# A feed-forward tile in every slot from 3 to 10 in the third and fifth stages of a four-layer sequence kernel

## The chip, the cores and the metric

One Trainium2 chip, all 8 cores. Each core works through its own 4 of the 32 sequences, and no core waits for another. The metric is device time in microseconds of the slowest core; times of a kernel are medians over runs.

## What is computed

The input is 32 sequences of 256 tokens with 256 features, and a condition vector of 64 numbers for each sequence. Four layers follow one another:

```python
x = layernorm(x) * w + b, shifted by tanh(cond @ lin_w.T + lin_b), again * w + b
x = x + alpha(cond) * attention(gamma * rmsnorm(x) + beta)          # 16 heads of 16
x = x + falpha(cond) * ((silu(h @ gate_w.T) * (h @ hidden_w.T)) @ out_w.T + out_b)
x = x + relu(x @ Wd(cond).T + bd) @ Wu(cond).T + bu                 # weights made from cond
h = rmsnorm(x) * (1 + cond @ norm_w.T)
x = x + act_quant(val * gelu(gate)) @ weight_quant(down_w).T        # val, gate = h @ up_w.T
```

In the third line `h` is the scaled rmsnorm of `x`, with 1024 hidden features. Matrix products of full precision are made of three products of high and low parts of both operands. `act_quant` rounds each token's 1024 values to at most 127 steps in each direction.

## The kernel before

The program is a software pipeline of seven `iteration`s, i from -1 to 5. The text counts them as stages, so the third is i = 1 and the fifth is i = 3. In iteration i a core prepares sequence i+1 (`front`), makes the attention of sequence i (`pairs`), the feed-forward layer of sequence i-1 (`ffn`) and the quantised end of sequence i-2 (`tail`). In the third stage there is a front, pairs and ffn, and no tail; in the fifth there is no front, but pairs, ffn and a tail (`TAIL_IN_PART = 3`, so sequence c = 1).

Each engine has its own program, written by hand in its order and tied to the others by semaphores: `block.tensor`, `block.scalar`, `block.vector`, `block.gpsimd` and `block.sync`. The first part of an iteration is a loop over slots 3 to 11. In a slot TensorE makes, for one pair of heads each, the scores whose maximum is to be found (`scores`, L488), a turn of keys and queries (`pair_in`, L476), a turn of the shifted queries (`pair_shift`, L503), scores laid out by key (`key_scores`, L519) and in some slots the product with the values (`values`, L535).

Among these stands a feed-forward tile: `hidden_tile(b, pairs, tail, f)` makes 128 of the 1024 hidden features, gate and hidden, as 12 products (L450) into bank M0 or M1 (`tile_bank`). ScalarE makes `th` from it (tanh, L1117), VectorE `gp` and `hf` (L1597, L1603), ScalarE `hh`, the high part (L1054), and GpSimd `hl`, the low part (`hidden_lo`, L1829), one slot later. Which tile stands in which slot is a table:

```python
TILE_AT = {3: 0, 4: 1, 5: 2, 7: 3, 8: 4, 9: 5, 10: 6, 11: 7}
```

After the slots `hidden_down` multiplies `hh` and `hl` with the outgoing weights into bank TB (L439), tiles 0 to 5 first, then tile 6, the last product with values, and tile 7.

Other work stands in the same slots. In the third stage, weights of the last layer are cut into high and low parts: ScalarE makes `wup_hi` in slots 8 to 11, GpSimd `wup_lo` (`up_low`, L1794) one piece after each of slots 9 to 11's `hl`, and five pieces behind the last `hl`; VectorE makes `wout_lo` in two halves in slots 9 and 10 (`out_low`, L1358), which the outgoing products need. GpSimd also adds the base to the made weights `hyp` (L1847) in slot 10, and VectorE and GpSimd normalise the next sequence in slots 6 and 7. In the fifth stage VectorE scales (`scaled_up`, L1480) and cuts (`quantise`, L1489) the second 128 tokens of the tail's sequence in slot 5; TensorE turns the result after the slots.

TensorE waits in `scores(i, p)` for the maximum (`maximum`, L1404) of the pair before, since both use the banks S.

Of the kernel before, what the change touches and what calls it, by code (L numbers as in the profile page):

```python
# [36 lines left out]
FT = HID // P  # L37
# [12 lines left out]


TAIL_IN_PART = SEQS - 1


def at(seq, per, n):

    return seq * per + n
# [8 lines left out]
def main_block(nc, ctx, d, t):  # L66
# [150 lines left out]
    FILL_AT = {(0, 4): 5, (0, 6): 6, (0, 7): 7, (0, 8): 8, (0, 9): 9, (0, 11): 10, (1, 3): 15}  # L217

    TILE_AT = {3: 0, 4: 1, 5: 2, 7: 3, 8: 4, 9: 5, 10: 6, 11: 7}
    TAIL_AT = 6  # L220


# [1 line left out]

    FREE_BANKS = S[:, 0, :], S[:, 1, :], ST[:, 0, :], ST[:, 1, :]

    def tile_bank(f, pairs):

        return (M0, M1)[(f if f < 3 else f + 1) % 2] if pairs else FREE_BANKS[f % len(FREE_BANKS)]


    UP_PIECES = 8
# [199 lines left out]
    def _(pe):  # L432
# [153 lines left out]
        def hidden_tile(b, pairs, tail, f, halves=(0, 1)):  # L586

            if b == 0 and f in (0, 1):

                pe.wait_ge(s["hyper_copied"], f + 3)  # L590
            if b == 0 and f % 2 == 0:
                pe.wait_ge(s["wgh_lo"], f * HIDDEN_PIECES // FT + 1)
            if f == 0 and 0 in halves:

                pe.wait_ge(s["bh_ready"], at(b, 2, 2))
                after(pe, s["ge_ready"], at(b, 4, 0))

            elif f == 1:
                after(pe, s["h3_ready"], at(b, 4, 0))
            elif not pairs and f >= len(FREE_BANKS):  # L600
                pe.wait_ge(s["hf_ready"], at(b, FT, f - len(FREE_BANKS) + 1))
            elif pairs and f >= 2:
                pe.wait_ge(s["hf_ready"], at(b, FT, 3 if f == 3 else f - 1))

            if tail and pairs and f == 3 and b != TAIL_IN_PART - 1:
                after(pe, s["hqt_ready"], at(b, 2, 0))
            if tail and pairs and f == 4 and b != TAIL_IN_PART - 1:
                after(pe, s["out_ready"], at(b, 2, 0))

            def low_ready():  # L610

                pe.wait_ge(s["bl_ready"], at(b, 2, 2))

            for g in halves:
                mm = product_as_ready(tile_bank(f, pairs)[:, g * L:(g + 1) * L],
                                      lambda x, k: t["wgh"][x][:, k, g * HID + f * P:g * HID + (f + 1) * P],
                                      lambda y, k: fed(b)[y][:, k, :], K, RIGHT_LO_LAST,
                                      low_ready if f == 0 and g == 0 else None)
            if 1 in halves:
                mm.then_inc(s["gu_full"], 1)  # L620
# [166 lines left out]
        def iteration(i, front, pairs, ffn, tail):  # L787
            a, b, c = i + 1, i - 1, i - 2
            for slot in range(EARLY, SLOTS):
                if slot == EARLY:  # L790
                    if ffn:
                        hidden_tile(b, pairs, tail, 0, (0,))
                    if pairs:
                        pair_in(i, slot)
                    if (i, slot) in FILL_AT:
                        hyper_fill(FILL_AT[i, slot])
                    if ffn:
                        hidden_tile(b, pairs, tail, 0, (1,))
                    if pairs:
                        key_scores(i, slot - 3)  # L800
                        pair_shift(i, slot - 2)
                    continue

                if pairs and slot <= TAIL_AT:
                    scores(i, slot - 1)
                if pairs and slot < PAIRS:
                    pair_in(i, slot)
                if pairs and TAIL_AT < slot <= PAIRS:
                    scores(i, slot - 1)
                if (i, slot) in FILL_AT:  # L810
                    hyper_fill(FILL_AT[i, slot])
                if tail and not ffn and slot == TAIL_AT:
                    last_output(c)
                if tail and pairs and i != TAIL_IN_PART and slot == TAIL_AT:
                    quantised_to_features(c, pairs, 0)
                if tail and pairs and i != TAIL_IN_PART and slot == TAIL_AT + 1:
                    for tt in range(T):
                        quantised_down(c, tt)
                if ffn and slot in TILE_AT:
                    hidden_tile(b, pairs, tail, TILE_AT[slot])  # L820
                if pairs and slot == TAIL_AT:
                    values(i, 0)
                if pairs and slot < PAIRS + 2:
                    pair_shift(i, slot - 2)
                if pairs and slot < PAIRS + 3:
                    key_scores(i, slot - 3)
                if tail and pairs and i != TAIL_IN_PART and slot == TAIL_AT:
                    quantised_to_features(c, pairs, 1)
                if pairs and slot >= 7 and slot % 2 and slot < SLOTS - 1:
                    values(i, (slot - 5) // 2)  # L830
# [155 lines left out]
    def _(act):  # L986
# [117 lines left out]
        def iteration(i, front, pairs, ffn, tail):  # L1104
            a, b, c = i + 1, i - 1, i - 2
            for slot in range(EARLY, SLOTS):
                if pairs and slot < PAIRS:
                    pair_out(i, slot)
                if ffn and pairs and slot in (EARLY + 1, EARLY + 2):
                    hidden_high(b, TILE_AT[slot - 1])  # L1110
                if pairs and EARLY < slot <= EARLY + 2:
                    shifted_q(i, slot - 2)
                if ffn and slot in TILE_AT:
                    f = TILE_AT[slot]

                    act.wait_ge(s["gu_full"], at(b, FT, f + 1))
                    A(th[:, f % 2, :], tile_bank(f, pairs)[:, 0:L], ACT.Tanh, scale=0.5).then_inc(s["th_ready"], 1)  # L1117
                if pairs and slot < PAIRS + 2 and slot not in (EARLY + 1, EARLY + 2):
                    shifted_q(i, slot - 2)
                if tail and (pairs or not ffn) and i != TAIL_IN_PART and slot == TAIL_AT:  # L1120
# [11 lines left out]
                if pairs and slot < PAIRS + 3:  # L1132
# [2 lines left out]
                    A(probs[:, p % P_BUFS, :, :, :].rearrange("p h k q -> p (h k q)"),  # L1135
                      ST[:, :, :].rearrange("p h n -> p (h n)"), ACT.Exp, scale=SCORE_SCALE
                      ).then_inc(s["exp_ready"], 1)
                if ffn and pairs and slot in TILE_AT and slot > EARLY + 1:
                    hidden_high(b, TILE_AT[slot])
                if ffn and not pairs and slot in TILE_AT and slot > EARLY:  # L1140
                    hidden_high(b, TILE_AT[slot] - 1)
                if pairs and slot == 7:
                    outputs(i, 0)
                if a == 0 and slot == PAIRS + 1:
# [141 lines left out]
    def _(dve):  # L1286
# [285 lines left out]
        def iteration(i, front, pairs, ffn, tail):  # L1572
            a, b, c = i + 1, i - 1, i - 2
            for slot in range(EARLY, SLOTS):
# [12 lines left out]
                    largest_half(c, 1)  # L1587
                if tail and (pairs or not ffn) and i != TAIL_IN_PART and slot == TAIL_AT + 1:
                    output(c)
                if ffn and slot in TILE_AT:  # L1590
                    f = TILE_AT[slot]
                    bk = tile_bank(f, pairs)
                    dve.wait_ge(s["th_ready"], at(b, FT, f + 1))
                    if not pairs:

# [9 lines left out]
                if tail and slot == TAIL_AT - 1:  # L1605
                    quant_scale(c, 1)
                    if c == SEQS - 1:
                        last_quantised(c)
                    else:
                        scaled_up(c, 1)  # L1610
                        quantise(c, 1)
                    output_scale(1)
                if front and slot == PAIRS - 2:

                    dve.wait_ge(s["x_loaded"], at(a, 16, 16))
# [156 lines left out]
    def _(pool):  # L1772
# [58 lines left out]
        def iteration(i, front, pairs, ffn, tail):  # L1831
# [6 lines left out]
                pool.tensor_tensor(xb[:, :, :], xr[:, :, :], frow[:, 1, :].unsqueeze(1).to_broadcast([P, T, D]),  # L1838
                                   ALU.add).then_inc(s["xb_ready"], 1)
            for slot in range(EARLY, SLOTS):  # L1840
                if ffn and slot - 1 in TILE_AT:
                    hidden_lo(b, TILE_AT[slot - 1])
                if ffn and slot == (10 if pairs else EARLY):

                    pool.wait_ge(s["hyp_loaded"], at(b, 32, 32))
# [20 lines left out]
            if i == 0:  # L1866
                for n in range(HIDDEN_PIECES - 1):
                    hidden_weight_low(n)
            if ffn:
                hidden_lo(b, FT - 1)  # L1870
            if i == 1:
                for n in range(3, UP_PIECES):
# [97 lines left out]
```

## Time and profile before

| | |
|---|---|
| median of 3 runs | 311.88 us (311.87 to 313.02) |
| the profiled execution's own time | 312.21 us |
| its span on the slowest core, core 0 | 310.4 us |
| spans of the eight cores | 304.5 to 310.4 us |
| TensorE busy on core 0 | 270.7 us (87%) |
| VectorE / ScalarE / GpSimd busy | 190.4 / 170.1 / 92.0 us |
| TensorE in the chain of waits | 57% of the span |

Busy time is a sum over the span. Which engine holds up the end is read from the timelines of a stage: an engine's row starts after an idle time only where something it needed came late, and the row's bracket says how long it stood and what came last. In the profiled execution the third stage's slots run from about 91 to 118 us on core 0 and the fifth's from about 212 to 240 us. `PE` is TensorE, `DVE` VectorE, `ACT` ScalarE, `POOL` GpSimd.

### The profile page before, as it was taken

To read this page: it belongs to the slowest core of one execution; us is meant where nothing else is said; L and a number is where in the kernel's file an instruction comes from. 1 tells how busy PE (TensorE), PEld (TensorE's weight loads), DVE (VectorE), ACT (ScalarE), POOL (GpSimd) and SP (SyncE) were. 2 spreads that over 40 slices of the span, in tenths; PEclk is the share of its full clock that TensorE was granted. 3 is DMA by queue.
4 is the path that set the end of the run, shared out by engine and by line. 5 is a ranking of instruction groups with operands and counts; after the bars stand their busy time and mean duration, and the time that the engine had idled before them with its cause. 6 is when DMAs were issued, how large, how long until landed. Compare 5 with 4: busy or idle time off the path is not lost.

```text
span 310.4 us, 5367 instructions; the slowest of 8 cores (304.5 to 310.4 us)
## 1 busy us (share of the span) xinstructions
PE 270.7 (87%) x2048; PEld 207.9 (67%) x2048; DVE 190.4 (61%) x396; ACT 170.1 (55%) x355; POOL 92.0 (30%) x102
## 2 busy tenths in 40 slices
PE   2458888769299998999998999999899999999994
PEld 0315444237167686887787888878678977899872
DVE  6466866355156892745899436388953337883475
ACT  2522475442456787556785775667837354645423
POOL 5101004196011299812021631210204121344200
PEclk9999999599859999999999999999979999999999
DMA  6999989999827100121000001200000003000000
GB/s 144 341 305 345 342 251 340 342 337 289 251 87 247 54 0 2 38 83 18 1 2 0 36 2 34 53 1 0 3 0 2 0 2 102 2 0 1 2 34 34
DMA packets 10709, 32.04 MB, mean 103 GB/s; under 512 B 1330, under 2 KB 5235, under 8 KB 8124
## 3 DMA queue, kind: packets, MB, share of 16 engines
q1 hardware_dynamic: 10454, 31.62, 32.3%
q8 instruction: 16, 0.26, 0.4%
q10 hardware_dynamic: 230, 0.08, 0.2%
q14 instruction: 9, 0.07, 0.1%
HBM read 29.58 MB, written 2.11 MB: 102 GB/s over the span
## 4 chain that ended last, share of the span: by engine, by line
PE 57%; DMA 19%; DVE 9%; ACT 4%; SPq 3%; POOL 3%; issue 2%; DVEq 0%
PE M L450 17%; DMA hload<-in_hyper 9%; DMA wout_in<-in_wout 7%; PE ST L450 5%; PE TB L439 5%; PE OB L450 3%; DMA rows_scratch<-rows 3%; PE S L488 3%; PE OB L535 2%; PE TB L476 2%; PE OB L439 2%; SPq L329 2%; PE ST L519 2%; PE M L582 2%; PE S L439 2%
## 5 line engine op out<-in xcount | busy, mean ns | idle before, releaser
L1404 DVE TENSOR_REDUCE mx<-S 128x4 f32<-128x1024 f32 x32 | 39.0, 1220 | 17.0 <-PE S L488 16.9
L1829 POOL TENSOR_TENSOR hl<-hf,hh 128x256 fp32r<-128x256 f32 x32 | 26.3, 821 | 76.4 <-ACT hh L1054 76.1
L1135 ACT ACTIVATE probs<-ST 128x1024 f32<-128x1024 f32 x32 | 32.9, 1029 | 1.7 <-PE ST L519 1.1
L450 PE MATMUL M<-bh,wgh_hi 128*128 128x256 f32 x96 | 28.3, 316 | 0.0
L582 PE MATMUL M<-hload,cond 128*32 128x512 f32 x128 | 19.7, 690 | 7.3 <-DMA hload<-in_hyper 7.3
L450 PE MATMUL M<-bh,wgh_lo 128*128 128x256 f32 x96 | 25.6, 288 | 0.0
L488 PE MATMUL S<-kq_t 64*128 64x256 f32 x128 | 16.3, 334 | 9.0 <-ACT kq_t L1037 6.9
L1037 ACT CAST kq_t<-TB 128x512 fp32r<-128x512 f32 x32 | 18.7, 586 | 9.1 <-PE TB L476 9.1
L450 PEld LDWEIGHTS M<-bh,wgh_hi 128*128 128x128 f32 x96 | 18.8, 195 | 4.2 <-issue 1.7
L1597 DVE SCALAR_TENSOR_TENSOR gp<-th,M 128x256 f32<-128x256 f32 x24 | 10.1, 420 | 18.2 <-ACT th L1117 18.2
L488 PEld LDWEIGHTS S<-kq_t 64*128 64x128 f32 x128 | 10.5, 198 | 15.3 <-ACT kq_t L1037 10.3
L1042 ACT CAST kq_t<-TB 128x256 fp32r<-128x256 f32 x32 | 11.9, 371 | 15.8 <-PE TB L503 15.8
L450 PE MATMUL M<-bl,wgh_hi 128*128 128x256 f32 x96 | 19.7, 287 | 0.0
L450 PEld LDWEIGHTS M<-bh,wgh_lo 128*128 128x128 f32 x96 | 18.9, 197 | 0.0
L1806 POOL TENSOR_TENSOR r<-v,half 128x2 f32<-128x2 f32 x15 | 10.5, 702 | 26.6 <-DVE v L1631 25.8
L1117 ACT ACTIVATE th<-M 128x256 f32<-128x256 f32 x24 | 9.3, 386 | 16.2 <-PE M L450 16.2
L439 PE MATMUL TB<-wout_hi,hh 128*128 128x256 f32 x56 | 16.6, 297 | 1.6 <-POOL hl L1829 1.5
L535 PE MATMUL OB<-probs,v_ext 128*32 128x256 f32 x256 | 17.9, 400 | 0.0
L519 PE MATMUL ST<-kq_t 64*128 64x256 f32 x128 | 16.7, 340 | 0.0
L1810 POOL TENSOR_TENSOR v<-ss,eps 128x2 f32<-128x2 f32 x11 | 2.5, 225 | 45.5 <-ACT bs L1030 34.0
L1054 ACT CAST hh<-hf 128x256 fp32r<-128x256 f32 x32 | 13.0, 407 | 5.3 <-DVE hf L1603 5.3
L503 PEld LDWEIGHTS TB<-ident_r,q_st 128*128 128x128 f32 x64 | 7.9, 145 | 11.9 <-issue 9.5
(289 smaller groups left out, 768.7 us busy)
## 6 DMA issues: line engine op xcount, KB each, us to landing
hload<-in_hyper SPq DMA_DIRECT2D x16, 1024.0 KB, 16.6
wgh_in<-in_wgh SPq DMA_DIRECT2D x2, 1024.0 KB, 17.3
wup_in<-in_wup SPq DMA_DIRECT2D x2, 1024.0 KB, 5.4
xin<-in_x SPq DMA_DIRECT2D x4, 256.0 KB, 9.0
wdn<-in_wdn SPq DMA_DIRECT2D x1, 1024.0 KB, 14.5
hyp_scratch<-hout SPq DMA_DIRECT2D x16, 64.0 KB, 8.4
wout_in<-in_wout SPq DMA_DIRECT2D x1, 1024.0 KB, 22.3
frow<-rows_scratch SPq DMA_DIRECT2D x4, 256.0 KB, 3.7
```

Source lines behind the costliest of these rows:

```text
L439: mm = pe.matmul(out, left(x, k), right(y, k), start=(start and k == 0 and n == 0), stop=(stop and k == chunks - 1 and n == len(PASSES) - 1))
L450: mm = pe.matmul(out, left(x, k), right(y, k), start=(step == 0 and k == 0 and n == 0), stop=(step == 1 and k == chunks - 1 and n == len(p ...
L488: mm = pe.matmul(S[:, h, tt * L:(tt + 1) * L], q_t[own, p % KV_BUFS, tt * P:(tt + 1) * P], k_t[own, p % KV_BUFS, :], start=True, stop=True)
L519: mm = pe.matmul(ST[:, h, kb * L:(kb + 1) * L], k_t[own, p % KV_BUFS, kb * P:(kb + 1) * P], q_t[own, p % KV_BUFS, :], start=True, stop=True)
L535: mm = pe.matmul(OB[32 * j:32 * j + 32, 0, (g % 2) * L:(g % 2 + 1) * L], v_ext[:, kb, 4 * g + j, :], probs[:, (2 * g + j // 2) % P_BUFS, j ...
L582: mm = pe.matmul(fill_bank(n)[g * GROUP:(g + 1) * GROUP, :], cond2[:, own:own + GROUP], hload[buf][:, g, :], start=(n % SHARE == 0), stop= ...
L1037: nc.scalar.copy(kq_t[:, buf, :], TB[:, 0, :]).then_inc(s["kq_ready"], 1)
L1042: nc.scalar.copy(q_t[:, p % KV_BUFS, :], TB[:, 0, 0:L]).then_inc(s["qm_ready"], 1)
L1054: nc.scalar.copy(hh[:, f, :], hf[:, f % 2, :]).then_inc(s["hh_ready"], 1)
L1135: A(probs[:, p % P_BUFS, :, :, :].rearrange("p h k q -> p (h k q)"), ST[:, :, :].rearrange("p h n -> p (h n)"), ACT.Exp, scale=SCORE_SCALE ...
L1404: dve.tensor_reduce(mx[:, :, 2 * p:2 * p + 2], S[:, :, :].rearrange("p h (t n) -> p t h n", t=T), AX.X, ALU.max).then_inc(s["max_ready"], 1)
L1829: pool.tensor_tensor(hl[:, f, :], hf[:, f % 2, :], hh[:, f, :], ALU.subtract).then_inc(s["hl_ready"], 1)
```

## The change

`EVEN_STAGES = (1, TAIL_IN_PART)` names the iterations 1 and 3. In these, tile f stands in slot 3 + f, so tile 3 is in slot 6, and tiles 4 to 7 stand one slot earlier than before; the banks of the tiles alternate throughout. The fifth stage's `quantise` of the second tokens moves from slot 5 to slot 6, behind that slot's tile. The other stages are as before.

```diff
+EVEN_STAGES = (1, TAIL_IN_PART)
...
+    TILE_EACH_SLOT = {EARLY + f: f for f in range(FT)}
...
+    def tiles(i):
...
+        return TILE_EACH_SLOT if i in EVEN_STAGES else TILE_AT
...
-        return (M0, M1)[(f if f < 3 else f + 1) % 2] if pairs else FREE_BANKS[f % len(FREE_BANKS)]
+    def tile_bank(b, f, pairs):
...
+        return (M0, M1)[(f if f < 3 or b + 1 in EVEN_STAGES else f + 1) % 2] if pairs else FREE_BANKS[f % len(FREE_BANKS)]
...
-                pe.wait_ge(s["hf_ready"], at(b, FT, 3 if f == 3 else f - 1))
+                pe.wait_ge(s["hf_ready"], at(b, FT, 3 if f == 3 and b + 1 not in EVEN_STAGES else f - 1))
...
-                if ffn and slot in TILE_AT:
-                    hidden_tile(b, pairs, tail, TILE_AT[slot])
+                if ffn and slot in tiles(i):
+                    hidden_tile(b, pairs, tail, tiles(i)[slot])
...
                         scaled_up(c, 1)
-                        quantise(c, 1)
+                        if i != TAIL_IN_PART:
+                            quantise(c, 1)
                     output_scale(1)
+                if i == TAIL_IN_PART and slot == TAIL_AT:
+                    quantise(c, 1)
...
-                if ffn and slot - 1 in TILE_AT:
-                    hidden_lo(b, TILE_AT[slot - 1])
+                if ffn and slot - 1 in tiles(i):
+                    hidden_lo(b, tiles(i)[slot - 1])
...
-            if ffn:
+            if ffn and SLOTS - 1 in tiles(i):
                 hidden_lo(b, FT - 1)
```

The same replacement of the table by `tiles(i)` stands in the programs of ScalarE and VectorE.

**TensorE, fifth stage, slot 6 and the start of slot 7.** Before (`S<-kq_t` is `scores`, `TB<-ident_r` a turn, `OB<-probs,v_ext` `values`, `ST<-kq_t` `key_scores`, `M<-bh` and `M<-bl` a tile):

```order
L488 MATMUL S<-kq_t 128x256 x4
L476 MATMUL TB<-ident_r,k_st 128x128 x2
L476 MATMUL TB<-ident_r,q_st 128x128 x2
L535 MATMUL OB<-probs,v_ext 32x256 x8
L503 MATMUL TB<-ident_r,q_st 128x128 x2
L519 MATMUL ST<-kq_t 128x256 x4
```

Now:

```order
L496 MATMUL S<-kq_t 128x256 x4
L484 MATMUL TB<-ident_r,k_st 128x128 x2
L484 MATMUL TB<-ident_r,q_st 128x128 x2
L458 MATMUL M<-bh,wgh_hi 128x256
L458 MATMUL M<-bh,wgh_lo 128x256
...
L458 MATMUL M<-bl,wgh_hi 128x256 x2
L543 MATMUL OB<-probs,v_ext 32x256 x8
L511 MATMUL TB<-ident_r,q_st 128x128 x2
L527 MATMUL ST<-kq_t 128x256 x4
```

The 12 products of tile 3 now stand between the turn of the last pair's keys and the product with values.

**VectorE, fifth stage, slots 5 and 6.** Before (`h_56<-h_56,qs` is `scaled_up`, `hq` `quantise`, `mx` with `q_st<-mx` `maximum`):

```order
L1480 TENSOR_SCALAR h_56<-h_56,qs 128x1024
L1489 TENSOR_SCALAR hq<-h_56 128x1024
L1475 TENSOR_SCALAR qi<-am,wmean 128x1
L1404 TENSOR_REDUCE mx<-S 128x2x2
L1407 TENSOR_SCALAR q_st<-mx 128x2x2
```

Now:

```order
L1488 TENSOR_SCALAR h_56<-h_56,qs 128x1024
L1483 TENSOR_SCALAR qi<-am,wmean 128x1
L1412 TENSOR_REDUCE mx<-S 128x2x2
L1415 TENSOR_SCALAR q_st<-mx 128x2x2
L1605 SCALAR_TENSOR_TENSOR gp<-th,M 128x256
L1611 SCALAR_TENSOR_TENSOR hf<-gp,M 128x256
L1497 TENSOR_SCALAR hq<-h_56 128x1024
```

`quantise` no longer stands ahead of the maximum of slot 6.

**GpSimd, third stage, from slot 10 to the first work after the slots.** Before:

```order
L1847 TENSOR_TENSOR hyp<-hyp,base 128x512
L1810 TENSOR_TENSOR v<-ss,eps 128x2
L1806 TENSOR_TENSOR r<-v,half 128x2
L1794 TENSOR_TENSOR wup_lo<-wup_in,wup_hi 128x512
L1829 TENSOR_TENSOR hl<-hf,hh 128x256
L1794 TENSOR_TENSOR wup_lo<-wup_in,wup_hi 128x512
L1829 TENSOR_TENSOR hl<-hf,hh 128x256
L1794 TENSOR_TENSOR wup_lo<-wup_in,wup_hi 128x512 x5
```

Now:

```order
L1858 TENSOR_TENSOR hyp<-hyp,base 128x512
L1821 TENSOR_TENSOR v<-ss,eps 128x2
L1817 TENSOR_TENSOR r<-v,half 128x2
L1805 TENSOR_TENSOR wup_lo<-wup_in,wup_hi 128x512
L1840 TENSOR_TENSOR hl<-hf,hh 128x256
L1805 TENSOR_TENSOR wup_lo<-wup_in,wup_hi 128x512 x6
```

One `hl` and one piece of `wup_lo` no longer stand between `hyp` and the last `hl`; the piece runs behind it.

## Rows read from the trace of the kernel before

**Rows 1.** Spans and mean granted clock of cores 0 and 2

```profile
core 0: 310.4 us, clock 0.967
...
core 2: 307.5 us, clock 0.978
```

**Rows 2.** Timeline of TensorE, third stage: start, us, operation, [idle before <- releaser]

```profile
121.27 0.39 PE L439 MATMUL TB<-wout_hi,hh 128*128 128x256 f32 x1 [1.17 <-POOL hl L1829]
...
123.20 0.38 PE L439 MATMUL TB<-wout_hi,hh 128*128 128x256 f32 x1 [0.31 <-POOL hl L1829]
```

**Rows 3.** Timeline of GpSimd, third stage

```profile
111.73 0.74 POOL L1829 TENSOR_TENSOR hl<-hf,hh 128x256 fp32r<-128x256 f32 x1
112.65 1.51 POOL L1829 TENSOR_TENSOR hl<-hf,hh 128x256 fp32r<-128x256 f32 x1 [0.17 <-ACT hh L1054]
114.12 1.28 POOL L1794 TENSOR_TENSOR wup_lo<-wup_in,wup_hi 128x512 fp32r<-128x512 f32 x1
...
117.05 1.30 POOL L1847 TENSOR_TENSOR hyp<-hyp,base 128x512 f32<-128x512 f32 x1
...
119.25 1.29 POOL L1794 TENSOR_TENSOR wup_lo<-wup_in,wup_hi 128x512 fp32r<-128x512 f32 x1
...
122.43 0.71 POOL L1829 TENSOR_TENSOR hl<-hf,hh 128x256 fp32r<-128x256 f32 x1
```

**Rows 4.** Timeline of VectorE, third stage

```profile
111.90 1.66 DVE L1358 TENSOR_TENSOR wout_lo<-wout_in,wout_hi 128x1024 fp32r<-128x1024 f32 x1
...
114.26 2.22 DVE L1358 TENSOR_TENSOR wout_lo<-wout_in,wout_hi 128x1024 fp32r<-128x1024 f32 x1
...
129.31 1.06 DVE L1687 TENSOR_TENSOR x<-xb,hf 128x512 f32<-128x512 f32 x1
```

**Rows 5.** Timeline of TensorE, fifth stage

```profile
221.28 1.07 PE L535 MATMUL OB<-probs,v_ext 128*32 128x256 f32 x16
222.89 0.34 PE L503 MATMUL TB<-ident_r,q_st 128*128 128x128 f32 x2 [0.54 <-ACT kq_t L1037]
...
225.47 0.70 PE L488 MATMUL S<-kq_t 64*128 64x256 f32 x4 [1.24 <-DVE mx L1404]
226.10 0.58 PE L450 MATMUL M<-bh,wgh_hi 128*128 128x256 f32 x1
...
228.82 0.38 PE L503 MATMUL TB<-ident_r,q_st 128*128 128x128 f32 x2
...
231.00 0.39 PE L450 MATMUL M<-bh,wgh_hi 128*128 128x256 f32 x1
...
232.52 0.29 PE L503 MATMUL TB<-ident_r,q_st 128*128 128x128 f32 x2
...
239.91 0.29 PE L439 MATMUL TB<-wout_hi,hh 128*128 128x256 f32 x1
...
242.40 1.07 PE L535 MATMUL OB<-probs,v_ext 128*32 128x256 f32 x16
```

**Rows 6.** Timeline of VectorE, fifth stage

```profile
222.97 1.10 DVE L1489 TENSOR_SCALAR hq<-h 128x1024 bf16<-128x1024 f32 x1
...
224.12 1.21 DVE L1404 TENSOR_REDUCE mx<-S 128x4 f32<-128x1024 f32 x1
...
248.49 0.69 DVE L1687 TENSOR_TENSOR x<-xb,hf 128x512 f32<-128x512 f32 x1
```

**Rows 7.** Core 0 by stretch: length, busy of PE, PEld, DVE, ACT, POOL, granted clock, DMA

```profile
82.30:92.50 10.20, 8.07 (x40) 5.32 (x41) 4.84 (x7) 6.64 (x17) 2.18 (x3) 0.50 0.35 112
...
222.00:229.00 7.00, 5.18 (x36) 4.25 (x28) 4.82 (x8) 2.62 (x5) 1.18 (x1) 0.76 0.00 1
```

**Rows 8.** The same of core 2

```profile
222.00:229.00 7.00, 5.74 (x56) 4.57 (x57) 5.16 (x9) 3.86 (x7) 0.74 (x1) 1.00 0.01 2
```

**Rows 9.** The page's costliest groups: count, busy and mean ns, idle before

```profile
L1829 POOL TENSOR_TENSOR hl<-hf,hh 128x256 fp32r<-128x256 f32 x32 | 26.3, 821 | 76.4 <-ACT hh L1054 76.1
L1135 ACT ACTIVATE probs<-ST 128x1024 f32<-128x1024 f32 x32 | 32.9, 1029 | 1.7 <-PE ST L519 1.1
```

More of the change, by code:

```diff
@@ L225, in main_block @@
     FREE_BANKS = S[:, 0, :], S[:, 1, :], ST[:, 0, :], ST[:, 1, :]
-    def tile_bank(f, pairs):
-        return (M0, M1)[(f if f < 3 else f + 1) % 2] if pairs else FREE_BANKS[f % len(FREE_BANKS)]
+    def tile_bank(b, f, pairs):
+        return (M0, M1)[(f if f < 3 or b + 1 in EVEN_STAGES else f + 1) % 2] if pairs else FREE_BANKS[f % len(FREE_BANKS)]
     UP_PIECES = 8
@@ L614, in hidden_tile @@
             for g in halves:
-                mm = product_as_ready(tile_bank(f, pairs)[:, g * L:(g + 1) * L],
+                mm = product_as_ready(tile_bank(b, f, pairs)[:, g * L:(g + 1) * L],
                                       lambda x, k: t["wgh"][x][:, k, g * HID + f * P:g * HID + (f + 1) * P],
@@ L1109, in iteration @@
                 if ffn and pairs and slot in (EARLY + 1, EARLY + 2):
-                    hidden_high(b, TILE_AT[slot - 1])
+                    hidden_high(b, tiles(i)[slot - 1])
                 if pairs and EARLY < slot <= EARLY + 2:
                     shifted_q(i, slot - 2)
-                if ffn and slot in TILE_AT:
-                    f = TILE_AT[slot]
+                if ffn and slot in tiles(i):
+                    f = tiles(i)[slot]
                     act.wait_ge(s["gu_full"], at(b, FT, f + 1))
-                    A(th[:, f % 2, :], tile_bank(f, pairs)[:, 0:L], ACT.Tanh, scale=0.5).then_inc(s["th_ready"], 1)
+                    A(th[:, f % 2, :], tile_bank(b, f, pairs)[:, 0:L], ACT.Tanh, scale=0.5).then_inc(s["th_ready"], 1)
                 if pairs and slot < PAIRS + 2 and slot not in (EARLY + 1, EARLY + 2):
@@ L1137, in iteration @@
                       ).then_inc(s["exp_ready"], 1)
[L1138 to L1141, printed above, removed]
+                if ffn and pairs and slot in tiles(i) and slot > EARLY + 1:
+                    hidden_high(b, tiles(i)[slot])
+                if ffn and not pairs and slot in tiles(i) and slot > EARLY:
+                    hidden_high(b, tiles(i)[slot] - 1)
                 if pairs and slot == 7:
@@ L1589, in iteration @@
                     output(c)
-                if ffn and slot in TILE_AT:
-                    f = TILE_AT[slot]
-                    bk = tile_bank(f, pairs)
+                if ffn and slot in tiles(i):
+                    f = tiles(i)[slot]
+                    bk = tile_bank(b, f, pairs)
                     dve.wait_ge(s["th_ready"], at(b, FT, f + 1))
```

## Prediction

> **What bounds the kernel now.** I read the spans of the cores first. The slowest core sets the time: core 0 takes 310.4 us and has the lowest mean clock of the two shown, core 2 takes 307.5 [rows 1]. The profiled execution took 312.21 us, so 1.8 us lie around the span, and it is 0.33 above the median of 311.88. Then I read the chain of waits, which runs on TensorE for 57% of the span. In the two stages that the change touches it leaves TensorE for longer at one place each: for GpSimd at the end of the third stage's slots, for VectorE in the middle of the fifth's. There I read TensorE's timeline for its idle times, and the timeline of the engine that each bracket names.
>
> In the **third stage** TensorE has two waits behind its slots, 1.17 us and 0.31 us, both for GpSimd's `hl` [rows 2]. GpSimd's rows from 112.65 to the last `hl` at 122.43 have no idle time in brackets [rows 3]: it is the engine that sets the end of this stage's slots. One more wait, 0.54 us in slot 6, stands in the same place as in the fifth stage and only brings TensorE earlier to the wait for GpSimd.
>
> In the **fifth stage** GpSimd has little to do and TensorE sets the pace. It stands 0.54 us for a copy by ScalarE in slot 6, and 1.24 us in slot 7 because `scores` needs a maximum that VectorE starts only at 224.12, behind `quantise` (222.97, 1.10 us) [rows 5, 6]. Right after that the tile in slot 7 takes from 226.10 to 228.82, 2.72 us, where the next takes from 231.00 to 232.52, 1.52 us [rows 5]. The clock explains it: core 0 is granted 0.76 on average from 222 to 229 (a mix of 2.4 and 1.2 GHz), and core 2 1.00 in the same stretch [rows 7, 8].
>
> **The change, part by part.** A moved tile takes with it 12 products on TensorE (1.52 us), `th` on ScalarE, `gp` and `hf` on VectorE, `hh` on ScalarE and `hl` on GpSimd. It issues no DMA, and SyncE's order is the same. No instruction is added or taken out, so every gain is a wait or a slow clock.
>
> *Fifth stage.* Tile 3 fills slot 6 with 1.52 us of TensorE work. The copy that TensorE stood for by 0.54 us is then ready when it comes to it, because ScalarE makes the copy ahead of the tile's `th`. The 1.24 us go too. `quantise` leaves the place ahead of the maximum, so the maximum starts about 1.10 earlier, near 223.0, and would let `scores` go near 224.4 instead of 225.47. TensorE itself now comes there at 225.47 less the waits of 1.24 and 0.54, plus 1.52 for the tile: 225.2. That is 0.8 us after the release, so the wait is gone. `quantise` itself is moved behind `hf` of tile 3 and ahead of the next maximum. It costs VectorE 0.7 to 1.1 us there, and VectorE has time: the next maximum is wanted only after a tile and a product with values (1.52 + 1.07) more. TensorE turns its result only after the slots and the outgoing products.
>
> With both waits gone in front of it, I expect the clock not to fall at this place. The fall costs 2.72 - 1.52 = 1.20 us on the tile and about 0.2 on the scores and turn beside it. Bounds: nothing, if core 0's clock falls whatever is done; 1.4 if it stays up. I take 1.4, since the fall came straight after the only long waits of that stage. Fifth stage: 0.54 + 1.24 + 1.4 = 3.2; with the small delays at which work restarts after a wait, **3.3 us**.
>
> What is late next at its end? In slot 11 there is no tile any more. After tile 7 in slot 10 TensorE has 0.4 us of scores by key, then the products 0 to 6 (239.91 to 242.40, 2.49 us) and the values (1.07) [rows 5], so it wants the last `hl` 3.9 us after the tile. `hh` waits behind `probs` (0.4 + 1.03), then takes 0.4, and `hl` about 0.8 [rows 9]: some 2.9 us with the handing over. One microsecond is left, and nothing waits. GpSimd's `hyp` (1.3 us) now stands between the `hl` of tiles 6 and 7, and has the 3.2 us between two tiles to fit in.
>
> *Third stage.* Here the tile in slot 6 only helps as far as GpSimd lets it. Between the `wup_lo` at 119.25 and the last `hl` at 122.43 lie 3.18 us. Now one piece of `wup_lo` alone, 1.28, lies there [rows 3]: 1.9 us less. Against it, slot 7 begins about 1.0 us later (1.52 for the tile less the 0.54 wait), and with it VectorE's normalisation of the next sequence, on which GpSimd waits before the `hl` at 111.73. I take 0.9. From that `hl` to `hyp` GpSimd then has the same list as before, 5.32 us. So the last `hl` starts near 121.4 instead of 122.43, and the stage gives **1.0 us**. TensorE comes to the outgoing products near 117.3, about when the second half of `wout_lo` is ready (before, it was ready at 114.26 + 2.22 = 116.5; VectorE is about as much later as GpSimd). TensorE then waits once, some 1.4 us, for the last `hl`.
>
> The 5.32 us hold a stretch: an `hl` takes 0.74, and 1.51 while VectorE works on `wout_lo`; and `wout_lo` takes 1.66 beside the one and 2.22 beside the `wup_lo` piece at 114.12 [rows 3, 4]. The two slow each other. If none of these meetings happened in the new order, the stage would give up to 2.5 us, where TensorE's own work would bound it; if one more full meeting happened, nothing. I keep 0 to 2.5 as bounds and take 1.0, since the order of the pieces and the distance to VectorE's two halves stay about the same. The Trainium skill, page "SBUF — State Buffer", section "SBUF: two separate sides", says that such a VectorE instruction with two inputs in SBUF and a GpSimd instruction that reads SBUF exclude each other for the whole instruction. The rows agree: 1.66 less the 0.57 for which the first `hl` still ran is 1.1, and 2.22 less the 1.14 of the piece still to run is 1.1.
>
> *Behind the third stage.* Six pieces of `wup_lo` instead of five now run behind the last `hl`, 7.7 us, to about 130. TensorE needs them only for the gates of the last layer, behind all its projections. VectorE's addition that ends the feed-forward part (before at 129.31, 1.06 us, against 0.69 undisturbed [rows 4, 6]) stays among them. Its cost is between 0.4 less and 0.9 more, the latter if it meets a whole piece; I take no change.
>
> **Sum.** 1.0 + 3.3 = 4.3 us. The profiled execution's 312.21 becomes 307.9; from the median of 311.88 it is **307.6 us**. The path behind each stage is TensorE's own, and nothing there waits for a transfer, so what is won at the end of the slots is kept.
>
> **The rivals.**
>
> *The fall of the clock stays.* Core 2 goes through the same code with the clock at 1.00 [rows 8], so waits alone don't make it fall; where it falls may be chance, and may come back at the third stage's single wait of 1.4 us, or the slowest core of a run may be one on which it didn't fall. For it: the two cores. Against: the page's strip of the granted clock shows no fall on core 0 after the third stage's two waits. Then only 1.0 + 1.9 = 2.9 are won: 309.0.
>
> *GpSimd and VectorE meet more in the third stage.* The last addition meets a whole piece (1.28 instead of 0.37: 0.9), and the stage's gain is used up. For it: six pieces run there instead of five. 311.9 - 3.4 = 308.5. By the page named above an instruction that comes second waits to the end of the other, which speaks for this rival.
>
> *Nothing changes.* The waits move on: VectorE, with `gp`, `hf` and the statistics in slot 6 of the third stage, and `hf` and `quantise` in the fifth, becomes the engine that sets each slot, and TensorE stands as long in slot 8 as it did in 7. Against it: VectorE's slot 6 in the fifth stage is some 1.2 + 0.9 + 0.7 = 2.8 us, below TensorE's tile, values, scores and turns, of which the first two alone are 2.6. It gives 311.9.
>
> *Slower: the clock.* TensorE stands once and longer ahead of the last outgoing product. If that makes the clock fall for as long as from 82.3 to 92.5, where it was 0.50 for 10.2 us [rows 7], some 5.1 us of work are lost in the third stage, and the fifth stage's clock is not mended either: 311.9 - 2.9 + 5.1 = 314.1. It decides from a low stretch of about 9 us. Against it: the stretch at 82 follows a time in which TensorE had little work, and 1.4 us is near the 1.17 after which nothing fell.
>
> **How the numbers follow.** My forecast has a chance of 0.59, with an own range of 306.3 to 308.4. The clock rival has 0.22 (309.0), the meeting 0.08 (308.5), no change 0.07 (311.9), slower 0.04 (314.1). About 0.5%, 1.6 us, is what a measurement can tell from no change; the first three are beyond it. The range of 306.1 to 309.8 holds these three with their bounds. Faster 0.89, within 0.5% 0.07, slower 0.04.
>
> **What would show it.** In TensorE's timeline of the fifth stage: no idle time over 0.3 us from slot 6 to the outgoing products, tiles of 1.5 us throughout, clock 1.00, and the stretch from slot 4's maximum to the outgoing products shorter by 3.3. In the third: one wait of 1.2 to 1.6 us for `hl` instead of two, and the last outgoing product of the first tokens about 1.0 earlier. I am wrong if a wait for a maximum or for `hf` stands in slots 6 to 8, or if the clock of the slowest core still falls in either stage.

## The result, and the profile after

The changed kernel took 308.72 us (median of 8 runs, 307.40 to 310.22); the kernel before, on the same chip, 312.98 (8 runs, 310.77 to 313.59). The ratio is 0.989, with a 95% interval from 0.986 to 0.993: faster by 3.4 us of 311.88, between 2.2 and 4.5. The difference of the two medians alone, 4.3, lies within that interval. The forecast was 307.6; the ratio times 311.88 gives 308.5. The profiled execution took 309.88 us, with a span of 308.1 on the slowest core, now core 6. In the later comparisons some executions, of whatever kernel, had a lower clock on one die and took some per cent longer; all medians and ratios below leave these out, and one kernel has no ratio for that reason.

Spans and mean granted clock by core, after:

```profile
core 3: 300.2 us, clock 0.983
...
core 6: 308.1 us, clock 0.961
```

**Third stage.** TensorE's timeline on core 6 (start, us, operation, idle before and its releaser), with the start and the end of the outgoing products of the first tokens and the values between them:

```profile
118.15 0.36 PE L447 MATMUL TB<-wout_hi,hh 128*128 128x256 f32 x1 [0.16 <-issue]
...
120.70 1.07 PE L543 MATMUL OB<-probs,v_ext 128*32 128x256 f32 x16
122.81 0.39 PE L447 MATMUL TB<-wout_hi,hh 128*128 128x256 f32 x1 [1.04 <-POOL hl L1840]
```

The two waits of 1.17 and 0.31 [rows 2] have become one of 1.04, and a short one of 0.16 at the first outgoing product. GpSimd in the same stretch:

```profile
113.29 0.74 POOL L1840 TENSOR_TENSOR hl<-hf,hh 128x256 fp32r<-128x256 f32 x1
114.21 1.50 POOL L1840 TENSOR_TENSOR hl<-hf,hh 128x256 fp32r<-128x256 f32 x1 [0.18 <-ACT hh L1062]
115.67 1.29 POOL L1805 TENSOR_TENSOR wup_lo<-wup_in,wup_hi 128x512 fp32r<-128x512 f32 x1
116.93 1.71 POOL L1840 TENSOR_TENSOR hl<-hf,hh 128x256 fp32r<-128x256 f32 x1
118.60 1.30 POOL L1858 TENSOR_TENSOR hyp<-hyp,base 128x512 f32<-128x512 f32 x1
...
120.79 1.29 POOL L1805 TENSOR_TENSOR wup_lo<-wup_in,wup_hi 128x512 fp32r<-128x512 f32 x1
122.03 0.73 POOL L1840 TENSOR_TENSOR hl<-hf,hh 128x256 fp32r<-128x256 f32 x1
122.71 8.40 POOL L1805 TENSOR_TENSOR wup_lo<-wup_in,wup_hi 128x512 fp32r<-128x512 f32 x6
```

From the `hl` at 113.29 to `hyp` at 118.60 are 5.31 us (before 111.73 to 117.05, 5.32 [rows 3]), and from `hyp` to the last `hl` 3.43 instead of 5.38. VectorE beside it:

```profile
96.81 1.22 DVE L1412 TENSOR_REDUCE mx<-S 128x4 f32<-128x1024 f32 x1
...
113.46 1.65 DVE L1366 TENSOR_TENSOR wout_lo<-wout_in,wout_hi 128x1024 fp32r<-128x1024 f32 x1
...
115.82 2.23 DVE L1366 TENSOR_TENSOR wout_lo<-wout_in,wout_hi 128x1024 fp32r<-128x1024 f32 x1
...
128.19 0.68 DVE L1693 TENSOR_TENSOR hf<-TB,frow 128x512 f32<-128x512 f32 x1
128.91 1.06 DVE L1698 TENSOR_TENSOR x<-xb,hf 128x512 f32<-128x512 f32 x1
```

1.65, 2.23 and 1.06 stand where 1.66, 2.22 and 1.06 stood [rows 4]: the meetings of the two engines are unchanged.

I measure a stage by VectorE, since each core starts it at another time: from the slot-4 maximum (`mx` at 96.81) to the start of the sum that takes the outgoing products (`hf<-TB,frow` at 128.19). Here that is 31.4 us. Before it was 32.4, on all eight cores within 0.1 in both kernels. From that sum to the fifth stage's slot-4 maximum are 87.0 to 87.1 us on every core of both kernels, so the 1.0 us is kept until there.

**Fifth stage.** TensorE on core 6, from the tile that now stands in slot 6 (220.80) over the values and the turn of the queries to the scores and the tile of slot 7:

```profile
220.80 0.35 PE L458 MATMUL M<-bh,wgh_hi 128*128 128x256 f32 x1
...
222.38 1.07 PE L543 MATMUL OB<-probs,v_ext 128*32 128x256 f32 x16
223.38 0.36 PE L511 MATMUL TB<-ident_r,q_st 128*128 128x128 f32 x2
...
224.66 0.50 PE L496 MATMUL S<-kq_t 64*128 64x256 f32 x4
225.10 0.39 PE L458 MATMUL M<-bh,wgh_hi 128*128 128x256 f32 x1
...
226.62 0.29 PE L511 MATMUL TB<-ident_r,q_st 128*128 128x128 f32 x2
```

There is no bracket at the turn of the queries (223.38) nor at the scores (224.66), where 0.54 and 1.24 stood [rows 5], and the tile behind takes 226.62 - 225.10 = 1.52 us, not 2.72. VectorE:

```profile
222.58 1.21 DVE L1412 TENSOR_REDUCE mx<-S 128x4 f32<-128x1024 f32 x1
...
224.36 0.42 DVE L1611 SCALAR_TENSOR_TENSOR hf<-gp,M 128x256 f32<-128x256 f32 x1
224.69 0.69 DVE L1497 TENSOR_SCALAR hq<-h 128x1024 bf16<-128x1024 f32 x1
225.30 1.22 DVE L1412 TENSOR_REDUCE mx<-S 128x4 f32<-128x1024 f32 x1
```

The maximum no longer stands behind `quantise`, which takes 0.69 in its new place instead of 1.10 [rows 6]. In the old place it started while GpSimd, in the kernel before, still had an `hl` running for 222.34 + 1.18 - 222.97 = 0.55 us; in the new one no instruction of GpSimd runs beside it:

```profile
222.34 1.18 POOL L1829 TENSOR_TENSOR hl<-hf,hh 128x256 fp32r<-128x256 f32 x1 [1.67 <-ACT hh L1054]
```

The two ends of the fifth stage's measure, again on VectorE of core 6:

```profile
215.25 1.22 DVE L1412 TENSOR_REDUCE mx<-S 128x4 f32<-128x1024 f32 x1
...
244.06 0.69 DVE L1693 TENSOR_TENSOR hf<-TB,frow 128x512 f32<-128x512 f32 x1 [0.55 <-PE TB L447]
```
Core 6 by stretch (length, busy PE, PEld, DVE, ACT, POOL, granted clock, DMA):

```profile
222.00:236.00 14.00, 13.97 (x140) 10.67 (x139) 8.54 (x17) 9.27 (x20) 4.78 (x6) 1.00 0.01 2
302.70:306.10 3.40, 2.73 (x16) 1.71 (x13) 1.30 (x3) 0.54 (x1) 0.00 (x0) 0.50 0.11 39
```

The first row is the gain: TensorE busy for 13.97 of 14.00 us, with the clock at 1.00. The measure of the stage gives 28.8 us (215.25 to 244.06), on all eight cores. Before, it was 30.6 on the five cores whose clock stayed up and 32.1 on cores 0, 3 and 5, whose clock fell: 1.8 and 3.3 us won. The second row is new: near the end the clock is at 0.50, the lower level of 1.2 GHz. The waits ahead of it are these:

```profile
300.81 0.61 PE L651 MATMUL M<-wdq,hq_t_last 128*128 128x256 bf16 x4 [1.10 <-ACT hq_t_last L1055]
302.22 0.40 PE L633 MATMUL M<-ident_b,hq 128*128 128x128 bf16 x4 [0.80 <-DVE hq L1508]
...
303.51 1.91 PE L651 MATMUL OB<-wdq,hq_t_last 128*128 128x256 bf16 x8
```

In the kernel before, core 0 has the same two waits, and no fall:

```profile
304.12 0.61 PE L643 MATMUL M<-wdq,hq_t_last 128*128 128x256 bf16 x4 [1.10 <-ACT hq_t_last L1047]
305.53 0.40 PE L625 MATMUL M<-ident_b,hq 128*128 128x128 bf16 x4 [0.80 <-DVE hq L1500]
...
306.61 1.14 PE L643 MATMUL OB<-wdq,hq_t_last 128*128 128x256 bf16 x8
```

The last eight products take 1.91 us instead of 1.14. Before, no core fell there; after, cores 2, 4 and 6 did. All eight cores of both kernels have the two waits, of 1.10 and 0.80 us within 0.01.

### The profile page after: what moved, and what is told of

It reads as the page before. It is cut to its first block, busy times and chain, and to the rows that moved or that the text cites. A ratio compares the mean times of both kernels' runs of the same rounds, so it can differ in the third digit from the quotient of the medians.

```text
span 308.1 us, 5367 instructions; the slowest of 8 cores (300.2 to 308.1 us)
## 1 busy us (share of the span) xinstructions
PE 274.3 (89%) x2048; PEld 208.4 (68%) x2048; DVE 189.8 (62%) x396; ACT 170.0 (55%) x355; POOL 92.1 (30%) x102
## 4 chain that ended last, share of the span: by engine, by line
PE 60%; DMA 19%; DVE 8%; SPq 4%; ACT 3%; POOL 3%; issue 2%; DVEq 0%; POOLq 0%
PE M L458 17%; DMA hload<-in_hyper 9%; DMA wout_in<-in_wout 7%; PE ST L458 5%; PE TB L447 5%; DMA rows_scratch<-rows 4%; PE OB L458 3%; PE OB L543 3%; PE S L496 3%; PE TB L484 2%; PE ST L527 2%; PE M L590 2%; PE OB L447 2%; PE S L447 2%; SPq L337 2%
## 5 line engine op out<-in xcount | busy, mean ns | idle before, releaser
L458 PE MATMUL M<-bh,wgh_hi 128*128 128x256 f32 x96 | 27.6, 309 | 0.0
L590 PE MATMUL M<-hload,cond 128*32 128x512 f32 x128 | 22.2, 775 | 5.4 <-DMA hload<-in_hyper 5.4
L447 PE MATMUL TB<-wout_lo,hh 128*128 128x256 f32 x56 | 15.6, 279 | 0.0
L447 PE MATMUL TB<-wout_hi,hl 128*128 128x256 f32 x56 | 15.6, 278 | 0.0
```

The source lines that it names most:

```text
L447: mm = pe.matmul(out, left(x, k), right(y, k), start=(start and k == 0 and n == 0), stop=(stop and k == chunks - 1 and n == len(PASSES) - 1))
L458: mm = pe.matmul(out, left(x, k), right(y, k), start=(step == 0 and k == 0 and n == 0), stop=(step == 1 and k == chunks - 1 and n == len(p ...
L590: mm = pe.matmul(fill_bank(n)[g * GROUP:(g + 1) * GROUP, :], cond2[:, own:own + GROUP], hload[buf][:, g, :], start=(n % SHARE == 0), stop= ...
```

## The experiments

First all profiles in one table. Each row is one profiled execution, eight cores. "Third" and "fifth" are the stretches from the slot-4 maximum to the sum; "fall, fifth" and "fall, end" count the cores of eight whose clock falls to 0.50 in the fifth stage's slots, or more than 2 us before the core's end behind the waits of 1.10 and 0.80.

| kernel | third, us | fifth, us | fall, fifth | fall, end |
|---|---|---|---|---|
| before | 32.4 | 30.6, with a fall 32.1 | 3 | 0 |
| after | 31.4 | 28.8 | 0 | 3 |
| third_only | 31.4 | 30.6, with a fall 32.0 | 4 | 0 |
| fifth_only | 32.4 | 28.8 | 0 | 4 |
| tiles_only | 31.4 | 29.2 | 0 | 6 |
| quantise_only | 32.4 | 29.5 | 0 | 2 |
| pieces_last | 30.4 | 28.8 | 0 | 2 |
| before_pieces_last | 30.6 | 30.6, with a fall 32.0 | 7 | 1 |
| tail_filled | 31.4 | 28.8 | 0 | 0 |
| wout_later | 31.4 | 28.8 | 0 | 3 |
| all_three | 30.4 | 28.8 | 0 | 0 |
| pieces_wout | 30.4 | 28.8 | 0 | 2 |
| change_again | 31.4 | 28.8 | 0 | 4 |

**third_only**: the change without its part in the fifth stage.

```diff
-EVEN_STAGES = (1, TAIL_IN_PART)
+EVEN_STAGES = (1,)
-                        if i != TAIL_IN_PART:
-                            quantise(c, 1)
+                        quantise(c, 1)
-                if i == TAIL_IN_PART and slot == TAIL_AT:
-                    quantise(c, 1)
```

> Only the third stage has the new table. If the parts add up, the stretch from the slot-4 maximum to the feed-forward sum in the third stage is 31.4 us instead of 32.4 on every core, the fifth stage is as before (30.6 us, 32.1 on a core whose clock falls there), and the time is 1.0 us under that of the kernel before. If the clock falls in the fifth stage because of the waits of 0.54 and 1.24 us, some of the eight cores, about three, fall there again. If the fall in the profile before was chance of that run, none or one does. A rival for the third stage: its gain needs the fifth's change, and it gives 0.

Measured: 311.20 us (10 runs) against 312.70 for the kernel before; ratio 0.9947 (0.9917 to 0.9977), which is 1.7 us with a margin of 0.9. The profile has 1.0 in the third stage and nothing in the fifth. Core 3 shows the old waits and the old fall, first in TensorE's timeline:

```profile
220.11 0.34 PE L511 MATMUL TB<-ident_r,q_st 128*128 128x128 f32 x2 [0.54 <-ACT kq_t L1045]
222.68 0.50 PE L496 MATMUL S<-kq_t 64*128 64x256 f32 x4 [1.24 <-DVE mx L1412]
```

and then by stretch:

```profile
223.50:226.90 3.40, 3.40 (x21) 2.94 (x24) 1.81 (x4) 0.84 (x3) 0.00 (x0) 0.50 0.00 0
```

**fifth_only**: the change without its part in the third stage.

```diff
-EVEN_STAGES = (1, TAIL_IN_PART)
+EVEN_STAGES = (TAIL_IN_PART,)
```

> Only the fifth stage has the new table and the later rounding. Adding up: the third stage 32.4 us as before, the fifth 28.8 us on every core, no fall of the clock between its slots and its end on any core, and the time 1.8 us lower where the slowest core did not fall before, 3.3 where it did: 2 to 3 us. The rival, that the clock falls there whatever TensorE waits for: two to four cores show a low stretch in the fifth stage, and the stretch is 30.2 us on them.

Measured: 308.50 us (4 runs) against the same 312.70; ratio 0.9876 (0.9823 to 0.9929), 3.9 us. The fifth stage carries most of the gain. The two parts do not touch each other: each stage has the length that it has in the full change. By time the two give 1.7 and 3.9 us, 5.6 together against 3.4 for the whole; the intervals (0.9, 1.7 and 1.1 us to either side) just leave room for that. So the split is taken from the stages of the traces, not from these times.

**tiles_only**: the whole table, but `quantise` left in slot 5 (the second half of the first diff above).

> The new table in both stages, with the rounding of the second tokens left in slot 5. My working has TensorE come to the scores of slot 7 some 1.5 us after leaving the waits out, at 225.2 in the old clock of time, and the maximum released at 225.47: a wait of 0.3 us, and the fifth stage 29.0 to 29.1 us instead of 28.8. If the later rounding is what matters, a wait of about 1.1 us stands there and the stage takes 29.9. If it does nothing, 28.8.

Measured: one run, 310.69 us. The fifth stage takes 29.2 on every core, 0.4 more than with the full change. TensorE on core 3:

```profile
226.07 0.50 PE L496 MATMUL S<-kq_t 64*128 64x256 f32 x4 [0.35 <-DVE mx L1412]
```

So the tile alone takes the 0.54 and 0.9 of the 1.24; on top of it, moving `quantise` is worth the last 0.35.

**quantise_only**: the old table, `quantise` moved.

```diff
-                        quantise(c, 1)
+                        if i != TAIL_IN_PART:
+                            quantise(c, 1)
+                if i == TAIL_IN_PART and slot == TAIL_AT:
+                    quantise(c, 1)
```

> The old table of tiles, with only the rounding of the second tokens moved to slot 6 of the fifth stage. VectorE's maximum is then 1.1 us earlier: the wait of 1.24 us falls to about 0.15, the wait of 0.54 us stays, and the fifth stage takes 29.5 us. If the clock falls through the waits, no core falls in that stage any more, as only 0.7 us of waiting is left; if it is chance, about three of eight cores still do and take 1.4 us more.

Measured: one run, 309.33 us. TensorE on core 0 keeps the first wait and has no second; about 0.15 of it was expected to stay:

```profile
218.57 0.34 PE L503 MATMUL TB<-ident_r,q_st 128*128 128x128 f32 x2 [0.54 <-ACT kq_t L1037]
...
220.02 0.50 PE L488 MATMUL S<-kq_t 64*128 64x256 f32 x4
```

No core falls in the fifth stage. The two halves of the edit overlap: the stage goes from 30.6 to 29.5 with `quantise` alone (1.1), to 29.2 with the tiles alone (1.4), to 28.8 with both (1.8). And the wait of 0.54 by itself brings no fall; the pair 0.54 and 1.24 brings one on 14 of 24 cores (before, third_only, before_pieces_last), while none of the 80 cores of the ten profiles without the 1.24 shows one.

**pieces_last** and **before_pieces_last**: no piece of `wup_lo` stands among the slots; all eight run behind the last `hl`. The edit is the same on the change and on the kernel before.

```diff
-    UP_LOW_AT = {9: (0,), 10: (1,), 11: (2,)}
+    UP_LOW_AT = {}
-                for n in range(3, UP_PIECES):
+                for n in range(UP_PIECES):
```

> The change, with all eight pieces of wup_lo behind GpSimd's last hl of the third stage instead of two ahead of it. If GpSimd's queue still sets the end of that stage, the last hl comes 2.5 us earlier, TensorE's wait of 1.0 us is gone, and the stretch from the slot-4 maximum to the feed-forward sum is 30.2 to 30.4 us instead of 31.4. If another wait takes its place (wout_lo, or VectorE's sum meeting a piece on GpSimd), it is 31.0 to 31.4. The fifth stage is 28.8 us either way.

> The kernel before, with all eight pieces of wup_lo behind the last hl. If GpSimd's queue alone held the third stage, its last hl is then bound by hf of tile 7 in slot 11, and the wait of 1.17 us shrinks: the stretch is 31.3 to 31.8 us instead of 32.4. The fifth stage is untouched, so a fall of the clock is expected in it on about four of the eight cores (seven of sixteen so far), with a stretch of 30.6 us without and 32.0 with it. If such falls in the fifth stage are chance of a run, none is as likely.

Measured: one run each, 308.24 and 311.38 us, beside 313.91 for the kernel before. The third stage takes 30.4 and 30.6; for before_pieces_last 31.3 to 31.8 was expected, so the pieces held up more than I thought. GpSimd of pieces_last, core 1:

```profile
115.59 1.12 POOL L1840 TENSOR_TENSOR hl<-hf,hh 128x256 fp32r<-128x256 f32 x1 [0.81 <-ACT hh L1062]
...
118.84 0.74 POOL L1840 TENSOR_TENSOR hl<-hf,hh 128x256 fp32r<-128x256 f32 x1
119.55 10.90 POOL L1805 TENSOR_TENSOR wup_lo<-wup_in,wup_hi 128x512 fp32r<-128x512 f32 x8
```

GpSimd now stands idle ahead of an `hl`, and TensorE has no wait for `hl` left, which shows that GpSimd was the bound of this stage. Even eight pieces behind the last `hl` delay nothing that can be seen: from the third stage's sum to the fifth's slot-4 maximum are 87.0 to 87.1 us here too. With the pieces gone the new table is worth 0.2 us here, 30.6 to 30.4: what it won in the third stage was relief for GpSimd, not better work for TensorE. before_pieces_last keeps the old fifth stage, and 7 of its cores fall there; one has two such stretches in a row (core 3, 33.4 us).

**tail_filled**: this kernel adds 14 products that nobody reads, so that TensorE is busy during the waits of 1.10 and 0.80 at the end: the first loop stands behind the turn of the first tokens, the second (over `range(FT - 2)`) ahead of the wait for the last `hq`.

```diff
+            for f in range(FT):
+                pe.matmul(ST[:, 1, 0:D], ident_b[:, :], t["wdq"][:, f, :], start=True, stop=True)
```

> The change, with 14 products that nobody reads put into TensorE's two waits of 1.1 and 0.8 us near the end (they add work to the computation and leave the output as it is). If the clock falls near the end because TensorE stands there, no core shows a low stretch that begins more than 2 us before its end (13 of 32 cores with the fifth stage mended did), the stretch from the fifth stage's sum to the end is 62.7 us on all cores instead of 62.7 to 64.6, and the slowest core gains 0.5 to 1.2 us. The rival: the products come in the way of the turns behind the waits and cost up to 0.5 us, and the falls stay.

Measured: 308.64 us (3 runs) against 313.91; ratio 0.9827 (0.9783 to 0.9871). TensorE, core 7:

```profile
299.28 1.04 PE L672 MATMUL ST<-wdq,ident_b 128*128 128x256 bf16 x8
300.54 0.61 PE L651 MATMUL M<-wdq,hq_t_last 128*128 128x256 bf16 x4 [0.23 <-ACT hq_t_last L1059]
300.99 0.82 PE L676 MATMUL ST<-wdq,ident_b 128*128 128x256 bf16 x6
301.96 0.40 PE L633 MATMUL M<-ident_b,hq 128*128 128x128 bf16 x4 [0.15 <-DVE hq L1512]
...
303.04 1.14 PE L651 MATMUL OB<-wdq,hq_t_last 128*128 128x256 bf16 x8
```

The falls at the end are gone, here and in all_three, on all 16 cores (the clock stays at 1.00 to within 1 us of the end), where 24 of 56 cores with the full or tiles-only fifth stage and no filler have one. (The expectation counts 13 of 32 cores; the four profiles that it speaks of have 15.) What a fall costs: from the fifth stage's sum to the end of a core are 63.9 us on average with one (24 cores, 63.4 to 64.6) and 62.9 without (32 cores, 62.5 to 63.6), so 1.0 us. With filler it is 63.0 (62.5 to 64.1), not 62.7 on all cores as expected. Over all 56 cores the average without filler is 63.3, so filler saves 0.3 us on an average core. On the slowest core no gain is shown: the interval meets that of the change.

**wout_later**: ScalarE casts the outgoing weights at the end of its iteration 0, not ahead of the copies that the third stage's first scores need. The chain of waits has a transfer of these weights for 7% of the span, both before and after the change.

```diff
-            if i == 0:
-                high("wout")
...
+            if i == 0:
+                high("wout")
```

> The change, with ScalarE's copy of the outgoing weights (1.90 us, for which it waited 6.7 us for a transfer on core 0) moved from the middle to the end of the second stage. If this wait in ScalarE's queue is what delays the scores there by 2 to 4 us, the third stage begins 2 to 4 us earlier on the slow cores, and the time falls by about 2 to 3 us. If the transfers bind anyway (the sixteenth part of the weights lands later than that copy), it falls by less than 1 us.

Measured: the profiled execution took 306.31 us, the only one that can be compared, so no ratio can be given. ScalarE of the changed kernel, core 6:

```profile
80.49 1.90 ACT L1025 CAST wout_hi<-wout_in 128x2048 fp32r<-128x2048 f32 x1 [4.89 <-DMA wout_in<-in_wout]
82.30 0.58 ACT L1223 COPY v_ext<-ST 128x512 f32<-128x512 f32 x1
82.78 0.59 ACT L1045 CAST kq_t<-TB 128x512 fp32r<-128x512 f32 x1
```

It stands 4.89 us for the transfer, and TensorE then 3.65 for the `kq_t` behind (bracket of its `S<-kq_t` at 83.42). From 80 to 95 us, core 6 of the change and core 3 of wout_later:

```profile
80.00:95.00 15.00, 10.55 (x55) 6.17 (x56) 5.34 (x9) 8.84 (x18) 2.19 (x3) 0.66 0.62 231
```

```profile
80.00:95.00 15.00, 12.85 (x107) 7.94 (x106) 8.71 (x16) 10.02 (x21) 2.18 (x3) 1.00 0.79 241
```

The clock stays at 1.00 and TensorE gets through 107 instructions instead of 55. This holds beyond the two cores shown: of the 80 cores of the ten profiles with the copy in its old place 63 have a stretch at 0.50 between 80 and 95 us, of the 24 with it moved one has. The slot-4 maximum of the third stage comes at 89.0 to 94.6 us on the eight cores, where the change has 90.1 to 97.7 and the kernel before 91.8 to 96.2. On average it comes at 91.9 us on the 24 cores and at 93.7 on the 80. A single profile proves little here: quantise_only, with the copy in its old place, has 89.2 to 94.3.

**all_three, pieces_wout, change_again**: the last three ran beside each other. all_three is tail_filled, wout_later and pieces_last together (with the 14 unread products), pieces_wout the last two of these, and change_again is the changed kernel as it is.

> The change with all three alterations: the eight pieces of wup_lo last, the copy of the outgoing weights at the end of the second stage, and the unread products in the two waits near the end. Adding up: the third stage 30.4 us, the fifth 28.8, the end 62.7 on most cores, no low clock between 80 and 95 us; 1.0 us from the pieces, 2 to 4 from the copy and about 0.5 from the products, so 304 to 306 us where the change has 308.7. If the parts cover one another (transfers bind the start again), 306.5 to 308.

> The same without the unread products near the end. If these are worth something, this is 0.3 to 1 us slower than with them, and about five of twelve cores show a low clock that begins more than 2 us before the core's end; if not, the two are within 0.3 us.

> The changed kernel once more, beside the other two on one chip. 1.0 us from the third stage and 1.8 from the fifth stage's waits are certain on every core; if what the clock saved in the fifth stage is given back near the end, the ratio to the kernel before is 0.990 to 0.992, and if it is kept, 0.985 to 0.987. No core falls in the fifth stage, and two to five of eight fall near the end.

Measured, beside 313.37 for the kernel before:

| kernel | us (median) | ratio, 95% interval |
|---|---|---|
| change_again | 309.14 | 0.986 (0.982 to 0.990) |
| all_three | 306.33 | 0.978 (0.974 to 0.982) |
| pieces_wout | 304.85 (three runs, 304.50 to 306.34) | 0.975 (0.967 to 0.982) |

Both are faster than the changed kernel: its fastest run beside them took 308.46 us, their slowest 307.31 and 306.34. In these profiles the slowest core has a span of 304.5 and 302.7 us. The interval of pieces_wout holds that of all_three, so the filler shows no gain and is left out of the best version. The change's gain came back on a second comparison: 0.986 beside 0.989. I had set 0.990 to 0.992 for a clock gain that is given back near the end and 0.985 to 0.987 for one that is kept; 0.986 is the second, while four of the eight cores show the fall. The interval holds both, so the time cannot decide it, and what follows on the fall at the end rests on the traces.

## Why the prediction was right or wrong

**The waits of the fifth stage** were right: both are gone, 1.8 us on every core (0.54 + 1.24 = 1.78), and nothing stands in their place. Without the move of `quantise` 0.35 of them stays, so the maximum was rightly made part of the argument, though the tile did more of it than `quantise` (1.4 and 1.1 us, each alone). Nothing waited at the stage's end either; the stretch from the first outgoing product to the sum grew by 0.12 us (7.85 to 7.97), which I had not priced.

**The clock of the fifth stage** was right in its place: 1.4 was predicted, and cores 0, 3 and 5 of the kernel before are 1.5 longer than the other five, while no core of any kernel without the wait for the maximum falls. So the rival "the fall of the clock stays" is out for this stage. Its argument, that core 2 went through the same waits with a full clock, held only this far: the waits are needed for the fall, and it follows them on some cores and not on others (14 of 24).

**The step that failed** is the sentence that what is won at the end of the slots is kept, because the path behind is TensorE's own. A fall near the end appears on some cores, 3 of 8 after, and costs 1.0 us on average; the slowest core was one of them. For the slowest cores of the two profiled executions, 0 before and 6 after, the working is 1.0 + 3.3 won in the stages, less 1.4 from the fifth stage's sum to the end (62.7 and 64.0 us), less the 0.6 by which core 6 starts the third stage later: 2.3, and the spans are 310.4 and 308.1. The metric picks out such cores: the slowest core of the profile is one with a fall in the fifth stage in 3 of 3 kernels with the old one, and one with a fall near the end in 6 of 8 with a mended one and no filler. How much of the 0.9 us between 4.3 predicted and 3.4 measured this explains is not shown, since the interval of 2.2 to 4.5 holds 4.3 as well. I had looked for a returning fall at the third stage's wait of 1.4, where none came, and not at the waits of 1.10 and 0.80 near the end, which stood in the trace of before. Why they seldom bring a fall in kernels with the old fifth stage is open: 1 of 24 cores there has one, 26 of 64 with a mended one and no filler. It is not that a fall in the fifth stage spares a core the one at the end: the 10 of those 24 cores without a fall in the fifth stage have none at the end either, and core 2 of before_pieces_last has both. Nor is it the length of the waits, which is the same on all of them. What differs from core to core is when they come, and no run here varies that alone.

**The third stage** was right in size: 1.0 predicted, 1.0 measured on every core. The single wait is 1.04, not 1.4, and so outside the 1.2 to 1.6 that I had named as its sign. TensorE began its outgoing products 0.2 later than I had it: 118.15 less the 0.6 by which core 6 starts the stage later than core 0 did before (its slot-4 maximum was at 96.2) is 117.5, against 117.3. It stood 0.16 there; the profile names no releaser, but VectorE's second half of `wout_lo`, which it needs, ended at 118.05, 0.10 ahead of the product. The list from the `hl` to `hyp` came out at 5.31 for 5.32. The Trainium skill, page "SBUF — State Buffer", section "SBUF: two separate sides", has a VectorE instruction with two inputs in SBUF and a GpSimd instruction that reads SBUF exclude each other for the whole instruction. The rows agree nearly: the `hl` at 116.93 takes 1.71, where an undisturbed one takes 0.74. Of it, 118.05 - 116.93 = 1.12 lie beside the `wout_lo` half and 0.59 behind it, where full exclusion would leave 0.74.

**The other rivals.** The measured 308.5 is the number of the rival in which the two engines meet more, and lies 0.1 outside the forecast's own range of 306.3 to 308.4. Its mechanism did not occur, so that agreement is chance: the last addition takes 1.06 as before, and the third stage gave its full 1.0. Nothing moved into the place of the waits. The long fall in the third stage did not come: after, no core has a low clock from 95.4 to 296 us.

**What the medians add.** The spread among cores, 300.2 to 308.1 us after, is largely set before the change's first slots begin: the third stage's slot-4 maximum comes at 96.8 and 97.7 on cores 6 and 5, and at 90.1 on core 3. The metric takes the slowest of eight, so this start matters as much as what was changed. It can be moved: with the copy of the outgoing weights later, it came 1.8 us earlier on average (24 cores against 80).

## What to carry to other kernels

Before you price a slow clock as a gain, look through the rest of the trace for the next pair of waits on TensorE: the waits themselves are won for good (1.0 and 1.8 us on every core here), while the clock may fall there instead, on some cores and not on others. Measure stages between two instructions on each core, not in absolute times, when the metric is the slowest of eight; 1.0 us was then plain on all eight cores, where the whole kernel needed ten runs to show 1.7 with a margin of 0.9. And where a table of work relieves the engine that sets the pace, try moving that engine's other work away first: in the third stage eight pieces behind the slots gave 1.8 us alone, the new table 1.0.

## What was unexpected of the hardware

The granted clock fell to 0.50 behind short waits: 1.24 us, with 0.54 some 2 us ahead of it, on 14 of 24 cores; 1.10 and 0.80 us on 26 of 64 with a mended fifth stage, and on 1 of 24 with the old one. A wait of 1.04 us alone in the third stage never did it, nor the old 1.17 with 0.31 behind. With unread products in the waits it stayed at 1.00 on 16 of 16 cores, to within 1 us of the end. The same `quantise` of 128 x 1024 took 1.10 us in its old place, beside an `hl` of GpSimd, and 0.69 in its new one, beside none; no run tests that alone.
